# Style stage: the order of SyncE's transfers, and the rows of the maxima on ScalarE's queue

### What is the reference?

```python
# L1: x and kv are [8, 256 channels, 512 positions]; h = 16 heads of d = 16 channels
q = jnp.einsum('oc,bct->bot', Wq, x) + bq[None, :, None]
k = jnp.einsum('oc,bct->bot', Wk, kv) + bk[None, :, None]
v = jnp.einsum('oc,bct->bot', Wv, kv) + bv[None, :, None]
attn = jnp.einsum('bhqd,bhdk->bhqk', q * scale, k)       # after the split into heads
attn = jnp.where(kv_mask[:, :, None, :], attn, -jnp.inf)
attn = jax.nn.softmax(attn, axis=-1)
mean = jnp.einsum('bhqk,bhkd->bhqd', attn, v)
ex2 = jnp.einsum('bhqk,bhkd->bhqd', attn, v * v)
std = jnp.sqrt(jax.nn.relu(ex2 - mean * mean))
xn = _masked_instance_norm(x, mask)                       # mean and variance over positions
out = (xn * std + mean) * mask.astype(x.dtype)
```

### What does the change do?

SyncE's `step` gets another order: the loads of the batch after next (`load_xc`, `load_keep`) go from the head of the step to behind `place_recips`, and the mask is placed behind the first rows. The rows of the maxima are written and placed by ScalarE's queue: the write at the end of the step in which they are made, the two placing transfers a step later, between that step's two exponentials. ScalarE's exponential for the reciprocals and VectorE's Newton step each move one step forward.

```diff
@@ SyncE
-                def place_max(b, par, half):
-                    (the function below, as one piece, on sp: wait max_made, write, wait max_written, place)
...
                 def step(b, par, first=False, second=False, tail=0):
                     pre = isinstance(b, int) and b < 0
                     late = not (pre or first)
-                    if tail < 1:
-                        load_xc(b + 2, 0)
                     if late:
                         move_moments(b - 1, 2)
-                    if tail < 1:
-                        load_xc(b + 2, 1)
                     if tail < 2:
                         write_rows(b, 0, 0)
                     if late:
                         move_moments(b - 1, 3)
                     if tail < 2:
-                        place_mask(b, par)
-                        if tail < 1:
-                            load_keep(b + 2)
                         write_rows(b, 0, 1)
                         for kind in range(2):
                             place_rows(b, par, 0, kind)
+                        place_mask(b, par)
                     if late:
                         place_recips(b - 1)
+                    if tail < 1:
+                        load_xc(b + 2, 0)
+                        load_xc(b + 2, 1)
+                        load_keep(b + 2)
                     if not pre:
-                        place_max(b, par, 1)
                         move_moments(b, 0)
...
                             place_rows(b, par, 1, kind)
-                        place_max(b, par, 0)
@@ ScalarE
+                def write_max(b, half):
+
+                    n = b + 1 - half
+                    act.wait_ge(max_made, 2 * n + half + 1)
+                    if not (isinstance(n, int) and n < 1):
+                        act.wait_ge(max_placed[half], 2 * DMA * n)
+                    nc.scalar.dma_start(max_rows[half], max_row[:, :].bitcast(F32)).then_inc(max_written, DMA)
+
+                def place_max(b, par, half):
+                    n = b + 1 - half
+                    p = par if half else 1 - par
+                    act.wait_ge(max_written, DMA * (2 * n + half + 1))
+                    for e in range(2):
+                        row = 64 * e + K_SCORE
+                        nc.scalar.dma_start(
+                            q_stack[row:row + 2, p, 4 * half:4 * half + 4, :].bitcast(F32),
+                            max_rows[half, HT * e:HT * e + HT, :].rearrange("(j l) t -> l j t", l=2)
+                            ).then_inc(max_placed[half], DMA)
...
                         if has_max(s, kind):
                             copy_max(b, s)
+                        if s > 0 and has_max(s - 1, kind):
+                            place_max(b, par, MAXES[s - 1])
                         if s == 1 and late:
                             copy_raw(b - 1, GROUPS - 1, second)
...
+                        if has_max(s, kind):
+                            write_max(b, MAXES[s])
                         if late:
                             if s == 1:
                                 copy_den(b - 1, second)
                             if s == 2:
                                 take_log(b - 1, second)
-                            if s == 3:
                                 rough_recip(b - 1)
@@ VectorE
+                        if s == 3 and late:
+                            newton_in(b - 1)
                         if s == 4 and late:
-                            newton_in(b - 1)
-                        if s == 5 and late:
                             keep_recips(b - 1)
...
+                        if s == 2 and late:
+                            recip_count(b - 1, second)
                         if s == 3 and late:
-                            recip_count(b - 1, second)
-                        if s == 4 and late:
                             newton_out(b - 1)
```

### Where does the old version spend its time?

The page is one execution under the profiler, slowest core; times in us unless marked ns, Lnnn a source line. Parts: engine busy times, 40 slices in busy tenths (PEclk is TensorE's granted clock), DMA queues, the critical chain, the costliest instruction groups (busy, mean ns, idle before and its releaser), DMA issues. The chain is left out here.

```text
span 1944.7 us, 32752 instructions
## 1 busy us (share of the span) xinstructions
PE 1634.2 (84%) x11072; PEld 1120.5 (58%) x11072; DVE 1158.8 (60%) x2295; ACT 970.3 (50%) x2059; POOL 328.3 (17%) x338
## 2 busy tenths in 40 slices
PE   5888899889888888589999999179898888889872
PEld 4777777767777777478888889133232232323310
DVE  5777777778777777632222221177677766777631
ACT  3666666656666666631111111015566555566563
POOL 3011111111111112122222221000130220311211
PEclk9999999999999999789999999669999988999986
DMA  6334444544444444420000000545455635655401
GB/s 200 70 99 102 100 98 109 160 116 126 116 116 116 116 115 117 162 82 33 33 33 32 33 22 22 155 104 125 119 135 141 149 91 135 158 124 129 107 35 61
DMA packets 140668, 199.13 MB, mean 102 GB/s; under 512 B 20508, under 2 KB 72356, under 8 KB 140548
## 3 DMA queue, kind: packets, MB, share of 16 engines
q1 hardware_dynamic: 137444, 187.08, 37.4%
q0 software_dynamic: 3104, 10.49, 1.8%
HBM read 93.75 MB, written 44.56 MB: 71 GB/s over the span
## 5 line engine op out<-in xcount | busy, mean ns | idle before, releaser
L1896 DVE TENSOR_REDUCE style_mx<-style_ps_a 128x2 f32<-128x1024 f32 x256 | 309.8, 1222 | 106.3 <-PE style_ps_a L2107 105.4
L1759 ACT ACTIVATE style_probs<-style_ps_s 128x1024 f32<-128x1024 f32 x256 | 262.0, 1023 | 171.8 <-PE style_ps_s L2131 169.4
L455 ACT ACTIVATE attn_sc<-attn_sc,attn_neg_max 128x256 f32<-128x256 f32 x512 | 254.3, 501 | 74.2 <-DVE attn_neg_max L613 72.8
L613 DVE CUSTOM_DVE_ANT_0 attn_sc<-attn_sc,attn_mask_add 128x256 f32<-128x256 f32 x512 | 207.8, 462 | 18.4 <-DVE attn_sc L602 0.2
L1166 DVE TENSOR_TENSOR mlp_g_lo<-mlp_g,mlp_g_hi 128x512 fp32r<-128x512 f32 x64 | 50.5, 789 | 277.2 <-POOL mlp_g_hi L1063 277.2
L465 ACT ACTIVATE attn_probs_t<-attn_ps_t 128x1024 f32<-128x1024 f32 x128 | 130.8, 1022 | 160.8 <-PE attn_ps_t L822 160.6
L2131 PEld LDWEIGHTS style_ps_s<-style_q_stack,style_k_stack 51*128 51x128 f32 x512 | 50.2, 192 | 269.2 <-ACT style_probs L1759 186.2
L602 DVE TENSOR_TENSOR attn_sc<-attn_ps_s,attn_mask_mul 128x1024 f32<-128x1024 f32 x128 | 155.6, 1216 | 82.6 <-PE attn_ps_s L810 60.0
L1119 ACT ACTIVATE mlp_g<-mlp_ps_h,mlp_b_col 128x256 f32<-128x256 f32 x128 | 53.8, 472 | 297.6 <-PE mlp_ps_h L1223 297.6
L2131 PE MATMUL style_ps_s<-style_q_stack,style_k_stack 51*128 51x512 f32 x512 | 135.1, 524 | 62.8 <-DMA style_q_stack<-style_max_rows 31.6
L822 PE MATMUL attn_ps_t<-attn_ident,attn_sc 128*128 128x128 f32 x1024 | 137.9, 279 | 16.9 <-ACT attn_probs_t L465 16.9
(11 more groups left out here) (175 smaller groups left out, 3481.3 us busy)
## 6 DMA issues: line engine op xcount, KB each, us to landing
attn_q_stack<-attn_qk_hi SPq DMA_DIRECT2D x256, 64.0 KB, 2.1
style_qk_rows<-style_qk_hi SPq DMA_DIRECT2D x32, 512.0 KB, 3.1
attn_k_stack<-attn_qk_hi SPq DMA_DIRECT2D x240, 64.0 KB, 2.0
style_q_stack<-style_qk_rows SPq DMA_DIRECT2D x32, 384.0 KB, 6.8
style_k_stack<-style_qk_rows SPq DMA_DIRECT2D x32, 384.0 KB, 9.4
attn_q_stack<-attn_qk_lo SPq DMA_DIRECT2D x128, 64.0 KB, 2.0
x<-attn_x_res SPq DMA_DIRECT2D x16, 512.0 KB, 3.0
style_qk_rows<-style_qk_lo SPq DMA_DIRECT2D x32, 256.0 KB, 3.7
```

Of the source, the lines that this page charges most:

```text
L455: nc.scalar.activation(sc[:, u % NS, h, t, :], sc[:, u % NS, h, t, :], ACT.Exp, bias=neg_max[:, u % NS, h, t:t + 1], scale=-1.0, accum_out ...
L613: nc.vector.tensor_tensor_reduce(out=sc[:, s, h, t, :], in0=sc[:, s, h, t, :], in1=mask_add[:, t, :], scale=-1.0, scalar=3e38, op0=ALU.add ...
L1759: nc.scalar.activation(probs[:, hg % 2, 2 * m:2 * m + 2, i, :], ps_s[:, :, :], ACT.Exp, scale=SCALE).then_inc(exped, 1)
L1896: nc.vector.tensor_reduce(mx[:, 2 * (m % 2) + i, m // 2 % 4::4], ps_a[:, half_of(b, key), :, :], axis=AX.X, op=ALU.max).then_inc(turn_read, 1)
```

### How long did it take before?

| | before |
|---|---|
| median of 3 runs | 1953.0 us (1950.13 to 1955.53) |
| profiled execution | 1946.44 us, span 1944.7 us |
| TensorE matmul busy | 84% of the span |
| VectorE, ScalarE, GpSimd busy | 60%, 50%, 17% |
| mean granted TensorE clock | 0.934 of full |
| DMA | 199.13 MB, mean 102 GB/s |

### Did it help?

The kernel now needs 0.57% more time.

The changed kernel takes 1964.7 us (median of 5 runs, 1961.5 to 1970.2) against 1955.5 us before (5 runs beside it, 1950.1 to 1956.6): ratio 1.0057, 95% interval 1.0035 to 1.0079. It is slower, where 1923 us was forecast. Its profiled execution took 1970.2 us, so that profile is at the slow end of its runs; the one before took 1946.4 us. So the two profiles differ by 23.8 us, where the medians differ by 9.1.

The account below looks back on a forecast made before the run. TensorE was taken to set the style stage's pace and lose time waiting for stacked rows. Shorter stall, less half clock and no keys' wait were summed to 4 to 5 us for each of seven batches, some 30 us: 1923 us, range 1901 to 1946.

Parts of the forecast that it names:

- the write of the maxima: Step 8: write falls from 6.5 to 3 to 5 us, as the reciprocals' transfers are mostly past by then.
- the strongest way to the other side: Moved loads just ahead of the maxima's write stretch it, and ScalarE delays exponentials: about 1962 us; slower 0.06.
- a delay by ScalarE: Steps 7 and 15: ScalarE, held by its wait for the write, delays the second exponential, 1 us in each.
- the chain of write and placement stays as it is: Step 0: the maxima's write and placing stay unchanged, so little is won there.
- 3.3 us forward: Reciprocals come one step (3.3 us) forward, so their transfers are mostly past when the maxima are written.
- The keys' wait: TensorE's wait for stacked keys, about 1 us, vanishes with the loads away from the head of the batch.
- the slow stretch: TensorE at half clock behind the step 8 stall, estimated at 4 us; half of it (2 us) goes.
- 2 to 3 us of stall: Step 8: TensorE's stall of 4.74 us for the maxima's rows shrinks by 2 to 3 us.
- the weight loads' 9.4 us: From 1400 us on: 29.9 + 9.4 us for maxima's rows and 6.6 for keys, some 46 us over about seven batches.

### Why was the prediction wrong?

TensorE needs the rows of the maxima at two places of a batch: at step 8, for the maxima that it turned at step 6, and at step 0 of the next batch, for those of step 14. A write to DRAM and then two placing transfers bring them.

**The main cause.** The change puts large transfers of SyncE into the time in which the small rows of the maxima travel, and TensorE waits for these rows. With two waits added, so that SyncE issues its loads at step 8 and the store and loads behind step 14 only when the maxima's rows have been placed, the kernel took 1953.3 us, ratio to the kernel before 0.9998 (0.9979 to 1.0017), against 1964.7 us and 1.0057 (1.0035 to 1.0079) without them. Both halves of the change do it, each in its own place. Each half alone lost more than the whole change, 1.0147 with the loads alone moved and 1.0104 with ScalarE's queue alone: ScalarE's queue eases step 8 (36.4 us of waits with the loads alone moved, 32.2 with both), and with the loads gone from the head of the batch less stands in the way at step 0 (19.7 us with the queue alone, 10.0 with both).

**At step 8 it is the moved loads.** 1 MB of loads, now issued right behind the reciprocals' transfers, meets the maxima's rows: the waits ahead of step 8 grew from 20.1 to 32.2 us over the five batches that load something, and fell from 9.8 to 5.0 us in the two that load nothing. With the loads alone moved the kernel took 1978.5 us.

The prediction had the write of the maxima fall from 6.5 us to 3 to 5, and left the placing behind it at 2 us. This is the step that failed. Over the five batches with loads the write took 6.1 us (6.0 before), and the placing took 4.8 us (2.4 before): 2.4 us in each of five batches, all of the 12 us by which the waits grew. With the rest of the change in place and the loads back at the head of the batch the two took 4.7 and 2.4 us.

The prediction had named the loads as the strongest way to the other side, at 1962 us, and given slower 6 in 100. The loads were what cost at step 8, but more in the placing (4.8 us against 2.4 with the loads back), on which the rival was silent, than in the write (6.1 against 4.7), which it had them stretch. That its time lies near the 1964.7 us is partly luck: its second half, a delay by ScalarE, did not come, and the loss at step 0, which the prediction left out, took that place.

**At step 0 it is ScalarE's queue, but not ScalarE.** The prediction said that at step 0 "the chain of write and placement stays as it is". It did not: as long as SyncE itself waited for the maxima's write, its store and loads could not start sooner. That wait was a brake for everything behind it. Without it SyncE runs ahead and issues a 512 KB load 2.9 us ahead of the maxima's write, which lands after 3.6 us instead of 2.6, and the waits at step 0 grow from 5.4 to 10.0 us. (The load and its times are of one batch; over six, the write took 3.4 us in the mean instead of 1.9, and 1.8 with SyncE held.) With ScalarE's queue alone, and the loads where they were, they grew to 19.7 us and the kernel took 1972.8 us. That is also why putting the loads back at the head of the step won nothing (1963.7 us): step 8 fell to 13.8 us, and step 0 rose to 19.8.

**The reciprocals' lead was eaten by a queue.** The prediction took it that a step earlier in compute is a step earlier in transfer, "3.3 us forward". The write of the reciprocals is issued 5.9 us ahead of the turn of the maxima instead of 2.1 (one batch), but it then travels among the stacked rows (queries and keys are four transfers of 384 KB) and the mask: issue to landing has a median of 5.7 us instead of 2.2. The four transfers that spread the reciprocals start at the turn, as before. So the gain that the forecast rested on did not come: with ScalarE's queue as the only change the maxima's write at step 8 took 4.8 us, and with the reciprocals a step earlier and the mask behind the rows besides it took 4.7. Where nothing else was loaded (batch 7, no rows to stack either) the lead was real: the wait was 5.03 us before, 2.91 with ScalarE's queue alone and 1.47 with the whole change.

**The keys' wait did not vanish.** TensorE's wait for the stacked keys, which the prediction took to go with the loads away from the head of the batch, was 6.6 us and is 7.0 us. It now ends on the mask's row, which the change put behind the keys: it took 8.3 us to land in the batch looked at. The head of SyncE's order was freed of loads, and the mask came to stand behind the keys.

**Half of the slow stretch did not go either.** The prediction took 2 us a batch off the time at half clock behind a stall. TensorE came back at half clock as before (granted clock 0.50, eight matmuls in 1.93 us), and from 1400 us on it was at half clock for 121.7 us instead of 103.2. The mean granted clock of the two profiled executions, 0.934 and 0.928, says less: the changed kernel's other four runs have 0.931 to 0.935.

**The sum.** The prediction's terms, 2 to 3 us of stall, 2 us of clock and 1 us of the keys' wait, add up to 5 to 6 us a batch, where it summed 4 to 5. Its count of what there was to win was too high: it added the weight loads' 9.4 us to the matmuls' 29.9, but 5.9 of them are the same stall as a matmul's wait of 5.03, and the other four waits of 0.9 us stand where no matmul waited.

**What held.** TensorE's waits for these rows do cost time, though not one for one: with SyncE held they fell from 47.2 to 25.0 us and the kernel's loss went, while 39.7 us of them with ScalarE's queue alone went with 1972.8 us, and 39.9 with the loads back at the head with 1963.7. ScalarE's wait between two exponentials, 31.1 us in ten waits, did not set the time: with that wait moved behind the second exponential the kernel took 1964.8 us against 1964.7. In one batch of the changed kernel the exponential that it delayed had ended by 1577.0 us, and the rows were placed at 1580.7. The prediction had named a delay by ScalarE as the second half of its rival; that half did not come.

The Trainium skill, page "DMA: Bandwidth & Descriptors", section "Issuing engines are not separate DMA queues", says that transfers from ScalarE, SyncE and GpSimd end up on the same 16 DMA engines and interleave. By that rule the small rows on ScalarE's queue still share the engines with SyncE's loads, and the trace agrees: in one batch the two placing transfers of 16 KB each, issued by ScalarE, took 5.2 us beside SyncE's loads, and 2.0 us where the loads were held. The same page's section "Queues, rings and completion order" says that each DMA engine takes turns between the queues that have work. That fits the 8.5 us that the write of the maxima took when SyncE issued it itself behind the reciprocals' spread and the loads, against 5.6 us on ScalarE's queue; but there it also stood behind the loads in time, so the two numbers don't measure the turn-taking alone.

Open: how the 9 us of the change's loss split between waits and clock, why the kernel with SyncE held won nothing over the one before with 10.3 us fewer of these waits, and how much the `keep` row costs. It was loaded last, and VectorE waited 26.5 us for it in five waits in the changed kernel. There the waits lie beside longer ones of TensorE; with SyncE held they come out, as 9.5 us of waits ahead of the projections. The mask's new place was not run alone. No run loaded that row early with the rest held.

### What carries over to other kernels?

Before moving a small, awaited transfer off a queue that issues in order, look at what stood behind it there: its wait kept the large transfers back, and without it they start sooner and meet it on the same DMA engines. Order on one queue is no order between two; if large transfers must not run beside a small one, they need a wait on its semaphore. And when a result is made earlier, read from the trace what is in flight at its new time of issue, since the landing is what counts.

### What did the runs show of the hardware that was not expected?

- Issue to landing of the maxima's write (16 partitions of 2 KB) went from 1.5 us to 8.5 us with what else was in flight on the 16 DMA engines. Its placing, two transfers of 16 KB, went from 1.9 to 5.2 us. The write of the reciprocals, 256 KB, took 2.0 us with little beside it and 5.7 us among stacked rows.
- Two rows of the mask, broadcast from one partition each, took 8.3 us to land behind four transfers of stacked rows, 384 KB each; ahead of them in the queue they had not shown up in any wait of TensorE.
- A second queue helped where it was issued on time: at step 8, in the two batches without loads, the waits fell from 9.8 to 5.8 us with ScalarE's queue as the only change.
